# Four turn strings rewritten: another order of two groups' steps on four engines

**Profiler page.** One profiled execution on the slowest core, in us unless ns is written; L12 is line 12 of the kernel. 1 busy time (PEld: TensorE's weight loads), 2 busy tenths in 40 slices (PEclk: granted clock), 3 DMA queues, 4 the chain that ended last, 5 costly groups with the idle time before them and its releaser, 6 DMA issues.

```text
span 139.4 us, 3167 instructions; the slowest of 8 cores (135.8 to 139.4 us)
## 1 busy us (share of the span) xinstructions
PE 112.1 (80%) x1268; PEld 87.7 (63%) x1268; DVE 98.3 (70%) x243; ACT 59.8 (43%) x125; POOL 39.6 (28%) x52
## 2 busy tenths in 40 slices
PE   0579986699997899477997899889997999857640
PEld 0577662587874667355784686668885798745430
DVE  0219796879799999856859879865975656244763
ACT  3700002308399665722036538151676353394330
POOL 6100002010109500436245134254022932223320
PEclk9999968689999999955599999999999999999985
DMA  3999999992497000000000000000000001000012
GB/s 91 211 294 278 290 299 248 293 411 110 104 213 138 5 0 0 7 0 0 0 0 0 0 0 2 5 0 0 0 5 5 2 0 38 5 5 0 5 37 76
DMA packets 4878, 11.07 MB, mean 79 GB/s; under 512 B 504, under 2 KB 3448, under 8 KB 4480
## 3 DMA queue, kind: packets, MB, share of 16 engines
q1 hardware_dynamic: 4304, 10.50, 27.2%
q10 hardware_dynamic: 560, 0.38, 1.1%
HBM read 10.33 MB, written 0.55 MB: 78 GB/s over the span
## 4 chain that ended last, share of the span: by engine, by line
PE 46%; issue 20%; DVE 14%; ACT 11%; POOL 5%; DMA 2%; POOLq 0%; DVEq 0%; ACTq 0%
PE bank L525 18%; PE bank L534 8%; PE bank L541 3%; PE bank L658 3%; DMA small<-in_small 2%; PE bank L673 2%; POOL z L365 2%; DVE prob L1028 2%; DVE nmax L1023 2%; ACT vbd L505 2%; PE bank L820 2%; PE bank L548 1%; PE bank L791 1%; DVE tmask L957 1%; PE bank L685 1%
## 5 line engine op out<-in xcount | busy, mean ns | idle before, releaser
L525 PE MATMUL bank<-ht,w 128*128 128x256 f32 x48 | 14.6, 465 | 1.9 <-ACT ht L451 1.1
L320 POOL TENSOR_TENSOR rstd<-mv,neg_half 128x2 f32<-128x2 f32 x8 | 5.6, 702 | 30.6 <-DVE mv L972 25.5
L525 PEld LDWEIGHTS bank<-ht,w 128*128 128x128 f32 x48 | 11.0, 237 | 4.7 <-ACT ht L451 1.5
L534 PE MATMUL bank<-w,ht 128*128 128x256 f32 x48 | 11.4, 383 | 0.8 <-ACT ht L488 0.7
L365 POOL TENSOR_TENSOR z<-z,max 128x320 f32<-128x320 f32 x8 | 5.8, 726 | 19.1 <-DVE max L1174 19.1
L525 PE MATMUL bank<-orow,w 128*128 128x80 f32 (+1 forms) x64 | 11.1, 329 | 0.1
L534 PEld LDWEIGHTS bank<-w,ht 128*128 128x128 f32 x48 | 9.0, 193 | 2.3 <-ACT ht L488 1.1
L525 PEld LDWEIGHTS bank<-orow,w 128*128 128x128 f32 x64 | 9.4, 191 | 1.0 <-ACT orow L491 0.3
L820 PE MATMUL bank<-ident,z 128*128 128x128 f32 x32 | 5.2, 285 | 4.1 <-ACT z L512 4.1
L569 PE MATMUL bank<-small,x 128*128 128x2 f32 x16 | 3.7, 351 | 5.8 <-DMA x<-in_x 5.8
L1170 DVE TENSOR_TENSOR z<-bank,tmask 128x160 f32<-128x160 f32 x16 | 4.4, 317 | 5.1 <-PE bank L807 5.1
(11 more groups left out here) (162 smaller groups left out, 272.1 us busy)
## 6 DMA issues: line engine op xcount, KB each, us to landing
w<-in_w SPq DMA_DIRECT2D x2, 1024.0 KB, 14.9
w<-in_w SPq DMA_DIRECT2D x1, 1792.0 KB, 24.8
sample_rows<-kept SPq DMA_DIRECT2D x2, 768.0 KB, 9.4
rowvec<-in_rowvec SPq DMA_DIRECT2D x1, 902.0 KB, 13.3
adj<-in_adj SPq DMA_DIRECT2D x1, 880.0 KB, 20.9
first_w<-in_first_w SPq DMA_DIRECT2D x1, 768.0 KB, 15.2
first_w<-in_first_w SPq DMA_DIRECT2D x1, 512.0 KB, 7.2
cond_row<-in_cond SPq DMA_DIRECT2D x2, 256.0 KB, 18.3
```

Source lines behind the costliest of these rows:

```text
L320: pool.tensor_tensor(rstd[g][:], mv[g][:, :, 1], neg_half[:], ALU.pow).then_inc(s[name + "_rs", g], 1)
L525: i = pe.matmul(dst[:, mh * n:(mh + 1) * n], W(name, k, mh * P, mh * P + P), rhs(k), start=(k == 0), stop=(k == KC - 1))
L534: i = pe.matmul(dst[:, t * C:(t + 1) * C], src[:, k, t * P:(t + 1) * P], W(name, k), start=(k == 0), stop=(k == KC - 1))
```

**Timings so far.**

| | before |
|---|---|
| time, median of 3 runs | 140.32 us (139.93 to 140.64) |
| the profiled execution: its time, and the span of its slowest core | 141.25 us, 139.4 us |
| spans of the eight cores | 135.8 to 139.4 us |
| PE matmul busy | 112.1 us (80%) |
| DVE busy | 98.3 us (70%) |
| ACT busy | 59.8 us (43%) |
| POOL busy | 39.6 us (28%) |
| chain that ended last | PE 46%, issue 20%, DVE 14%, ACT 11%, POOL 5%, DMA 2% |

**Reference program.**

```python
x = _L0_cond_ref(x, c, c)          # keep half of the channels by rank of r ** (1 / mean), then a random mask
x = _L1_cond_ref(x, c, ...)        # norm -> q, k, v -> softmax attention, 16 heads -> projection, norm, + rest
x = _L2_cond_ref(x, c, c, ...)     # norm -> softmax(q), softmax(k), linear attention -> norm, silu, projection
x = _L3_cond_ref(x, c, adj, ...)   # projection -> two attentions onto 20 rows with masks from adj -> relu, + x
```

**Change tried.** The strings of all four engines are replaced. Each stream keeps its own steps in their order; only how the streams are interleaved changes. In the strings before, the third letter `j` of DVE (a reduction over the label products) stands between steps of layer 1; in the new ones it stands right after the step that writes x2 of group 0. On ACT all four `i` steps (clearing `vbd` and `vbd3`) now stand within the first eight letters. On POOL the fourth and fifth `i` (filling the slots of `vbd3`), which wait for those, stand later. On PE the second side product comes after the first transpose of group 0 in layer 1, and near the end group 1 has more turns ahead of the last ones of group 0.

```diff
 ORDER = {
-    "act": "pipaa0a010i10i001a1001000111aa011a1i1000000110101101001100001000100a111101111111",
-    "pool": "ii01ii10aa0i000111a0010110010010a0a101110111",
-    "pe": "pqpqpqappqqpqpaqa0a0010011110a0001a00a10010101101111100a00000100110a11011001010010a00010010a1001001111101011111110111",
-    "dve": "ppqpqpqpqpaqa00a011001j0100101a10101000j101a11j10a1001100001000000110011011101110j011001001000111101111110011",
+    "act": "ippiia0ia01aaa100100100100101a1011a1100100001010a1101001100001001110110011101111",
+    "pool": "ii01ia1a00i0a001i11001a0110010010001a1110111",
+    "pe": "pqppqqappqqpqpaq0a001aaa0a011110000100100110a0110111110001000000110110110010a100100a0010010100a1011111101011111010111",
+    "dve": "ppqppqqpqpqa0a010aa1001j0010011110010001110j11010j011100000000001100101110a1111j0011001001000111101111100a111",
 }
```

**Effect.** Slower: a run takes 0.62% more time than it did.

The changed kernel took 141.5 us (median of 22 runs) where the kernel before took 140.53 us (median of 22 runs). The ratio is 1.0062, with a 95% interval of 1.0035 to 1.0088: slower by 0.6%. The profiled execution took 140.94 us, with a slowest span of 139.1 us, the other cores from 136.5 us up. In some executions of the later series, and in the profile of the kernel with filled idle time, two or four of the cores had a mean granted clock of about 0.8; the ratios leave such executions out, and means of that kernel are over its cores 0 to 5.

A forecast was written before the change was run, and what follows sets the result against it. Only waits could change, where their chain runs through an engine held by a step not yet needed, mostly DVE at 41 to 60 us. Terms -0.8 - 0.3 - 0.3 + 0.4 + 0.3 = -0.7 us, -1.2 with spared clock: 139.1 us, range 136.9 to 141.0.

The forecast's parts named there:

- The residual sum of group 0: Layer 1, DVE: with the 1.98 us reduction moved behind it, 0.8 us kept, as its projection comes only some 0.8 us earlier.
- The reduction: DVE, layer 1: behind x2 of group 0, where DVE waits about 0.8 us anyway, it still costs about 1.2 us.
- The scale of group 0: POOL, 57.6 to 59.35 us: no longer behind a held slot fill, x2 about 1 us sooner, 0.3 us counted.
- The side product behind the first transpose: At the start of the kernel: moving it there costs about 0.3 us.
- Layer 2: Stays bound by PE and its round trips, so the change gives 0.
- a transpose was to leave the path: Layer 3: a transpose of group 0 leaves the path ahead of the turns behind group 1's first exponential, saving 0.3 us.
- two steps of ACT: Layer 3: two steps of group 0 now between group 1's on ACT take about 0.4 us back.
- Less waiting of PE: Some chance that it spares the low clock (eight matmuls 3.78 instead of 1.99 us), making -0.7 us into -1.2 us.
- The rival for the other side: PE, idle longer near 22 and 58 us, slows one more projection: 1.8 us, about 141.6 us; slower by over 0.5%: 0.21.

**Why the prediction was wrong.**

The forecast was 139.1 us, faster by about 1%; measured were 141.5 us against 140.53 us, slower by 0.6%. The main cause is the TensorE clock in the last 20 us, which fell from full to half. The new strings move one product of group 0 (0.69 us of PE work) behind PE's wait for group 1's first exponential in layer 3. The wait grows from 1.42 to 2.05 us, in the profile the clock falls in it or right behind it on 7 of 8 cores, and the stretch from group 1's first affinities in layer 3 to the last sum, the tail, takes 20.3 instead of 18.3 us. With the tail of the changed kernel put back to the old order the kernel took 0.9906 of the time of before (139.2 us); with only the tail changed it took 1.0155 (142.7 us); with the whole change and twelve transposes that nobody reads in that wait it took 0.9899 (139.1 us).

The steps of the prediction, one by one:

- The residual sum of group 0 was to come 0.8 us earlier, as a reduction of 1.98 us on DVE leaves its path. The direction was right, the term too small: it came 2.5 us earlier on the mean of the cores. Of that, 0.9 us was there before layer 1 began, and the prediction had no term for it: three small steps for the second side product (L926 to L928) stood ahead of the masking of x on DVE and now stand behind it. In the kernel before, DVE:

```profile
18.87 0.19 DVE L926 TENSOR_SCALAR esil<-esil 128x64 f32<-128x64 f32 x1
19.09 0.55 DVE L927 RECIPROCAL esil<-esil 128x64 f32<-128x64 f32 x1
19.68 0.22 DVE L928 TENSOR_TENSOR fsil<-small,esil 128x64 f32<-128x64 f32 x1
19.82 0.68 DVE L997 TENSOR_TENSOR x<-x,bank 128x512 f32<-128x512 f32 x1
```

In the changed kernel, DVE:

```profile
16.98 0.69 DVE L997 TENSOR_TENSOR x<-x,bank 128x512 f32<-128x512 f32 x1
...
18.78 0.15 DVE L926 TENSOR_SCALAR esil<-esil 128x64 f32<-128x64 f32 x1
```

The other 1.6 us lie between the masking of x and the residual sum, where the reduction no longer stands; no run separates it from the other turns that changed there.
- The reduction was to cost 1.2 us at its new place. On the slowest core it cost nothing: group 0's normalized rows were there at 59.1 us, and PE was busy with group 1's projection until 60.3 us. On all eight cores PE took them 0.7 us or more after they were ready.
- The scale of group 0 was to come about 1 us sooner, as a slot fill on POOL no longer waits for a clearing on ACT, and 0.3 us of it were to count. The 1 us was right: from the residual sum to x2 of group 0 (L1039 to L1052) it was 4.49 us and is 3.49 us. That any of it counted is not seen, as the reduction took its place: the normalized rows were ready 8.1 us after the residual sum in both kernels.
- The side product behind the first transpose was to cost 0.3 us. From the masking of x to group 0's first projection (L997 to L525) it was 6.17 us (19.82 to 25.99) on the slowest core before and is 6.41 us (16.98 to 23.39) on the slowest core now, but on the mean of the cores it was 6.45 and is 6.42 us. The stretch took 6.2 to 7.3 us on the eight cores before and 6.4 us on all eight now, so the mean lost nothing.
- Layer 2 was to give 0. This step failed. It was argued from PE being busy, not from what the moved transpose would find. It stands ahead of group 0's value projection, and its input, normalized rows of group 1, comes from a chain through DVE and POOL that ended 1.2 us later on five cores. The stretch from group 1's residual sum to layer 3 grew by 0.8 us on the mean: it had been 35.6 to 35.7 us on four cores, whose clock was back by the first projection of layer 2, and is 37.3 us or more on all. With the old turns of layer 2 and of the tail put back it was 35.7 to 35.8 us again on seven cores.
- In layer 3 a transpose was to leave the path for 0.3 us, and two steps of ACT to take 0.4 us back, together +0.1 us. This is the step that failed and decided the sign: the stretch grew by 2.0 us, because the term priced every PE row at full clock. As a statement on the order it was close: the one core that kept its clock took 18.56 us for the tail, where the mean of before was 18.34 us. The old order had a wait of 1.42 us there, which one product kept from being 2.05 us.
- Less waiting of PE was given some chance to spare the low clock, and to make the sum of -0.7 us one of -1.2 us. The forecast of 139.1 us was taken from that second figure; the sum alone gives 139.6 us. The opposite came. The half clock near 55 to 65 us stayed (eight matmuls in 3.78 us on the slowest core of both kernels), and another was added. The rival for the other side, more matmuls at the low clock and about 141.6 us, had the right kind of mechanism, but looked for it near 22 and 58 us; the fall that decided came at 120 us, and that its time was met to 0.1 us is luck.

The Trainium skill, "TensorE: Matmul & The Clock Gate", section "What's actually happening", says that the throttled state is the default and that activity releases it. It also says that the clock gate's observation is not reset when a kernel starts, so that the point of the transition varies. This case's traces agree that the point varies: the same 2.05 us of idle time brought half clock on seven cores (the four transposes behind it took 0.82 to 1.12 us) and left one at full clock (0.66 us).

**What to carry to other kernels.**

Ahead of a change of order, look at each wait of TensorE in stretches where it is only half busy, and ask what the new order takes out of the work around it: a wait that grew by 0.63 us cost 2 us here, since small matmuls behind it ran at half clock. In this kernel independent work of the other group was worth more ahead of such a wait than behind it, and where there was none, matmuls that nobody reads paid for themselves (1.6%). A step moved forward on an engine that takes its steps in order is worth checking for its own inputs: it brings its wait along, and the whole queue behind it pays. And a mean over cores can hide two cases: the moved transpose of layer 2 cost 1.7 us where the clock was back early and nothing where it was not.

**What was not expected of the hardware.**

The clock fell on a wait of TensorE of only 2.05 us, on most cores and not on all. The length of one wait does not decide it: near 128 us, at waits of 1.04 to 1.09 us, the clock fell on one core of the kernel before and on two of the kernel with the twelve added transposes (four transposes took 1.04 and 1.12 us). How long it stayed low then differed much: from 19.4 us for the tail on one core to 22.4 us on another with identical instructions. A kernel whose time is that of the slowest of eight cores pays more than the mean: over 16 executions before and 14 now, the mean span of the cores grew by 0.4 us (137.5 to 137.9) and that of the slowest core by 0.7 us (138.8 to 139.5). And the busy share of PE is higher where its clock is lower. The window of 120 to 125 us on the slowest core of the changed kernel (window, length, busy us and instructions of PE, PEld, DVE, ACT and POOL, granted clock, DMA share, GB/s):

```profile
120.00:125.00 5.00, 4.56 (x55) 3.81 (x56) 1.10 (x4) 2.30 (x5) 0.00 (x0) 0.50 0.01 3
```

The same window of the same kernel on core 3, which kept its clock (it is 2 us behind in its work, so the two windows hold other pieces of it):

```profile
120.00:125.00 5.00, 2.95 (x58) 2.28 (x57) 1.73 (x6) 4.17 (x9) 0.72 (x1) 1.00 0.01 3
```

A PE that is busy for 4.56 of 5 us at half clock did 55 matmuls, one that is busy for 2.95 us did 58. Busy time alone doesn't tell a fuller engine from a slower one; the clock has to be read beside it.
